# Projection weights in four tensors, with V's 32 bytes further on

### What does this kernel compute?

```python
# 1: a mix of 8 experts, chosen by cond: one 64x64 matrix for each sequence
att = softmax(gelu(gelu(cond @ W0 + b0) @ W1 + b1) @ W2 + b2)
y = einsum('boi,bih->boh', einsum('bk,koi->boi', att, weight), x) + (att @ bias_k)[:, :, None]
# 2: attention with 8 heads of 64, causal, on y
q, k, v = split(y @ w_qkv.T + b_qkv, 3, axis=-1)          # w_qkv: 1536 x 1024
x = x + softmax_attention(q, k, v) @ w_o.T + b_o
# 3, 4: a grouped convolution with 9 taps, then a product with a matrix of signs
x = x + scale * (conv(x, conv_w) + cond @ c_weight.T + fside) @ (2 * kernel - 1)
```

### What was edited?

The weights, which were two tensors (high and low) of 8 chunks x 1536 columns, become four: Q's and K's high and low parts with 1024 columns a chunk, and V's high and low parts with 512. A tensor of 32 bytes a partition, which nothing reads, stands between the two pairs. The filler behind the second stage's tensors grows by 64 bytes, so that y stays where it was modulo 64. Shapes, order and waits of all instructions stay.

```diff
+GRAIN = 8
...
-            w_hi = weights.enter_context(nc.sbuf_tensor("w_hi", [P, HC, QKV], F32R))
-            w_lo = weights.enter_context(nc.sbuf_tensor("w_lo", [P, HC, QKV], F32R))
+            w_hi = [weights.enter_context(nc.sbuf_tensor("wqk_hi", [P, HC, 2 * PART], F32R))]
+            w_lo = [weights.enter_context(nc.sbuf_tensor("wqk_lo", [P, HC, 2 * PART], F32R))]
+            weights.enter_context(nc.sbuf_tensor("grain", [P, GRAIN], F32))
+            w_hi.append(weights.enter_context(nc.sbuf_tensor("wv_hi", [P, HC, PART], F32R)))
+            w_lo.append(weights.enter_context(nc.sbuf_tensor("wv_lo", [P, HC, PART], F32R)))
...
-        sb("weights_rest", [P, 2 * HC * QKV - (2 * HP * HID + 4 * GROUPS * P + 2 * HP * P + 2 * HID)])
+        sb("weights_rest", [P, 2 * HC * QKV + 2 * GRAIN - (2 * HP * HID + 4 * GROUPS * P + 2 * HP * P + 2 * HID)])
...
         def wt_out(w, n):
             f, half = n // 2, n % 2
-            return w[:, 4 * half:4 * half + 4, f * P:(f + 1) * P]
+            part, col = (w[0], f * P) if f < 2 * PART // P else (w[1], f * P - 2 * PART)
+            return part[:, 4 * half:4 * half + 4, col:col + P]
...
-                            for w, y in ((w_hi, y_hi), (w_hi, y_lo), (w_lo, y_hi)):
+                            for w, y in ((w_hi[0], y_hi), (w_hi[0], y_lo), (w_lo[0], y_hi)):
...
-                        for y, w in ((y_hi, w_hi), (y_hi, w_lo), (y_lo, w_hi)):
-                            last = pe.matmul(qkv_ps[e][:, :], y[:, slot, h, e * P:(e + 1) * P], w[:, h, 2 * PART:3 * PART],
+                        for y, w in ((y_hi, w_hi[1]), (y_hi, w_lo[1]), (y_lo, w_hi[1])):
+                            last = pe.matmul(qkv_ps[e][:, :], y[:, slot, h, e * P:(e + 1) * P], w[:, h, :],
                                              start=(n == 0), stop=(n == 3 * HC - 1))
```

### What does the profiler show before the change?

One profiled execution on the slowest core, in us unless ns is written; L12 is line 12 of the kernel. 1 busy time (PEld: TensorE's weight loads), 2 busy tenths in 40 slices (PEclk: granted clock), 3 DMA queues, 4 the chain that ended last, 5 costly groups with the idle time before them and its releaser, 6 DMA issues. The chain is left out here.

```text
span 2353.9 us, 52891 instructions
## 1 busy us (share of the span) xinstructions
PE 2298.1 (98%) x21158; PEld 2034.5 (86%) x21158; DVE 1365.3 (58%) x1982; ACT 367.8 (16%) x620; POOL 608.6 (26%) x405
## 2 busy tenths in 40 slices
PE   6999999999999999999999699999999999999998
PEld 5999898989898989898989488888888888888887
DVE  4345454545454545454546667667766667666664
ACT  3011111111111111111111121111111111111111
POOL 1112121212121212121211233333333333333333
PEclk9999999999999999999999799999999999999999
DMA  6311111111111111111110276555555555555553
GB/s 211 100 48 45 49 47 47 43 51 43 52 43 51 43 52 43 51 43 51 43 51 15 72 211 197 187 182 191 192 190 178 192 192 191 180 191 190 191 184 114
DMA packets 173532, 261.58 MB, mean 111 GB/s; under 512 B 29557, under 2 KB 112501, under 8 KB 173173
## 3 DMA queue, kind: packets, MB, share of 16 engines
q1 hardware_dynamic: 173372, 259.06, 33.8%
HBM read 172.74 MB, written 86.25 MB: 110 GB/s over the span
## 5 line engine op out<-in xcount | busy, mean ns | idle before, releaser
L807 PE MATMUL qkv_ps<-y_hi,w_hi 128*128 128x256 f32 x2048 | 580.0, 283 | 8.5 <-issue 4.7
L807 PE MATMUL qkv_ps<-y_lo,w_hi 128*128 128x256 f32 x2048 | 572.8, 280 | 0.0
L807 PE MATMUL qkv_ps<-y_hi,w_lo 128*128 128x256 f32 x2048 | 571.4, 279 | 0.0
L807 PEld LDWEIGHTS qkv_ps<-y_hi,w_hi 128*128 128x128 f32 x2048 | 384.8, 188 | 19.3 <-issue 9.2
L1201 PE MATMUL ffn_ps<-signs,conv_lo 128*128 128x512 f32 x1024 | 401.4, 392 | 0.0
L1201 PE MATMUL ffn_ps<-signs,conv_hi 128*128 128x512 f32 x1024 | 401.3, 392 | 0.0
L807 PEld LDWEIGHTS qkv_ps<-y_lo,w_hi 128*128 128x128 f32 x2048 | 385.0, 188 | 0.8
L807 PEld LDWEIGHTS qkv_ps<-y_hi,w_lo 128*128 128x128 f32 x2048 | 385.0, 188 | 0.0
L1043 POOL TENSOR_TENSOR win_lo<-win,win_hi 128x1032 fp32r<-128x1032 f32 x64 | 170.1, 2658 | 635.0 <-ACT win_hi L1068 635.0
L413 POOL TENSOR_TENSOR y_lo<-y_sum,y_hi 128x512 fp32r<-128x512 f32 x128 | 162.5, 1291 | 652.5 <-ACT y_hi L479 652.5
L1143 DVE SCALAR_TENSOR_TENSOR result<-ffn_ps,scale_sb,x_res 128x512 f32<-128x512 f32 x128 | 147.3, 1150 | 155.6 <-PE ffn_ps L1201 155.6
(11 more groups left out here) (132 smaller groups left out, 3125.3 us busy)
## 6 DMA issues: line engine op xcount, KB each, us to landing
x_sb<-in_x_dram SPq DMA_DIRECT2D x64, 512.0 KB, 3.1
x_res<-in_x_dram SPq DMA_DIRECT2D x64, 512.0 KB, 4.2
x_d<-x SPq DMA_DIRECT2D x64, 512.0 KB, 3.0
win<-x_d SPq DMA_DIRECT2D x512, 64.0 KB, 2.9
x_res<-x_d SPq DMA_DIRECT2D x64, 512.0 KB, 5.2
out_dram<-result SPq DMA_DIRECT2D x64, 512.0 KB, 3.0
vals_d<-vals SPq DMA_DIRECT2D x64, 256.0 KB, 2.7
vals_in<-vals_d SPq DMA_DIRECT2D x64, 256.0 KB, 3.2
```

What stands on the lines that cost most here:

```text
L807: last = pe.matmul(qkv_ps[i % 2][:, half * 2 * P:(half + 1) * 2 * P], w[:, h, cols], y[:, slot, h, :], start=(n == 0), stop=(n == 3 * HC - 1))
```

### How fast was the old version?

| what | value |
|---|---|
| time, median of 3 runs | 2355.19 us (2355.14 to 2357.5) |
| the profiled execution's own time | 2355.66 us |
| its span | 2353.9 us |
| TensorE busy (PE) | 2298.1 us, 98% |
| VectorE busy (DVE) | 1365.3 us, 58% |
| GpSimd busy (POOL) | 608.6 us, 26% |
| ScalarE busy (ACT) | 367.8 us, 16% |
| PE busy from 600 to 700 us (attention) | 99.21 of 100 us |
| PE busy from 1000 to 1100 us (attention) | 99.17 of 100 us |
| PE busy from 1400 to 1500 us (second stage) | 100.00 of 100 us |
| DMA, GB/s, in those three stretches | 39, 44, 192 |
| granted TensorE clock in those stretches | 1.00 |

### What did the forecast say?

The prediction took TensorE to bound the attention stage; V's 1536 matmuls, each 3.8 to 5.7 ns faster, would save 5.8 to 8.8 us, taken as 7.5 us, giving 2347.7 us, range 2341 to 2356.

### What happened to the run time?

The kernel needs nearly the same time, 0.4% more.

The changed kernel takes 2365.09 us (median of 6 runs, 2362.82 to 2366.35) where the kernel before took 2355.16 us beside it (6 runs, 2353.59 to 2357.5). The ratio is 1.004, with a 95% interval of 1.0027 to 1.0053: it is slower. The profiled execution spans 2364.6 us at a granted clock of 0.991, as before.

A forecast was written before the change was run, and what follows sets the result against it.

The forecast's parts named there:

- TensorE sets the pace, so what its matmuls cost goes nearly whole into the time: Attention stage: TensorE is busy over 99% of every steady stretch, so matmul cost goes nearly whole into the time.
- all of its 7.5 us for V: Attention stage: gain taken for V's 1536 matmuls, from 5.8 to 8.8 us, as not hidden behind another engine.
- V's operands come to match, which is worth 3.8 to 5.7 ns each: V's 512-column matmuls: 233.2 ns while operands differ by 32 bytes modulo 64; matching them saves 3.8 to 5.7 ns each.
- The prediction's two comparisons in the second stage: Matched 512-column matmuls there: feed-forward product 229.4 ns, output projection 227.5 ns, set against V's 233.2 ns.
- Q and K stay mismatched, so nothing moves there: Q's and K's 256-column matmuls, 117.0 ns: short ones may prefer a mismatch, and these stay mismatched.
- The convolution's 120.0 ns: Later stage's 256-column convolutions, taken as matched: 120.0 ns against mismatched Q and K at 117.0 ns.
- The other side: the shorter step of Q's and K's weights might cost 2 ns each, 12.3 us, near 2360 us: Strongest rival, Q's and K's 6144 matmuls: 12.3 us lost, near 2360 us with V's gain; slower given 0.12.
- The difference between the stages might not be alignment, and then nothing moves: Weaker rival: V's gap to the later stage isn't alignment, so time stays; within 0.2% given 0.28.

### Why was the prediction wrong?

The main cause: the filler that the change lengthens moves y, the operand that Q's, K's and V's matmuls share, by 64 bytes, and the spacing from start to start in a stream of matmuls with a weight load each depends on the distance between the addresses of their two operands. Q's and K's 6144 matmuls went from 117.2 to 119.9 ns, 6144 x (119.93 - 117.16) ns = 17.0 us on the engine that sets the pace. With nothing but 64 bytes of filler ahead of y added to the kernel before, they took 119.9 ns and the kernel 2367.75 us, against 2355.58 us beside it; with the weights moved by the same 64 bytes too, they took 117.1 ns and the kernel 2356.14 us.

All kernels side by side; the distance is y's start minus the weights', modulo 512, and ns is the mean from start to start in a stream (for Q and K y moves and the weights are stationary, for V the reverse):

| kernel | Q, K: distance, ns | V: distance, ns | time, us | ratio to before |
|---|---|---|---|---|
| before | 32, 117.2 | 32, 233.1 | 2355.16 | 1 |
| the change | 96, 119.9 | 64, 233.3 | 2365.09 | 1.004 (1.0027 to 1.0053) |
| only the split into four | 32, 117.0 | 32, 233.1 | 2355.8 | 1.0001 (0.9992 to 1.0011) |
| before, y and its neighbours 64 on | 96, 119.9 | 96, 234.1 | 2367.75 | 1.0056 (1.0039 to 1.0073) |
| the change, y 64 further on | 160, 118.4 | 128, 232.7 | 2358.39 | 1.0014 (1.0004 to 1.0023) |
| before, y and weights 64 on | 32, 117.1 | 32, 233.1 | 2356.14 | 1.0003 (0.9994 to 1.0013) |
| before, y alone 64 on | 96, 119.9 | 96, 234.1 | 2368.28 | 1.0057 (1.004 to 1.0073) |
| the change, y back in place | 32, 117.4 | 0, 228.0 | 2351.1 | 0.9978 (0.9969 to 0.9987) |

Point by point:

- *TensorE sets the pace, so what its matmuls cost goes nearly whole into the time.* The first half is right. The second is too strong: of 17.0 us, 9.9 arrived. With slower matmuls TensorE came later to the places where it would have waited: in each step Q and K took 0.50 us more, and the last part of V and the second expert mix, with the waits behind them, 0.25 us less. The idle time ahead of Q's and K's high x high matmuls fell from 8.5 to 3.7 us. The prediction took all of its 7.5 us for V because no other engine would hide the gain; with V's gain alone, 7.7 us on TensorE, 3.6 arrived: that idle time rose from 8.5 to 11.3 us, and Q's and K's spacing from 117.2 to 117.4 ns.
- *V's operands come to match, which is worth 3.8 to 5.7 ns each.* This step failed, though not in its size. It took "both at a multiple of 64" for the match. V at distance 64 runs at 233.3 ns and at 128 at 232.7, no better or hardly better than at 32 (233.1). At distance 0 it runs at 228.0, 5.0 ns less, and that kernel is faster than before by the ratio 0.9978. The prediction's two comparisons in the second stage were one group for it, yet they differ: the output projection, with 226.9 ns on average, has its operands at distance 0 modulo 512, and the product with the signs, with 229.4, has them 192 apart. No run moved that stage's operands, so this fits the distance and is not shown by it.
- *Q and K stay mismatched, so nothing moves there.* This is the step that lost the time: "mismatched" was one class, and y's move by 64 bytes was put at nothing. Distances 32, 96 and 160 are all 32 modulo 64, and the spacing is 117.2, 119.9 and 118.4 ns. The convolution's 120.0 ns, which the prediction set against Q and K as a matched pair, was no such pair: its tensors start 64 bytes apart modulo 512, and its moving operand starts 516 bytes further on from group to group (129 columns) and 4 bytes from its first shift to its second, so that its distance changes from matmul to matmul.
- *The other side: the shorter step of Q's and K's weights might cost 2 ns each, 12.3 us, near 2360 us.* The right instructions, and a price not far from the measured 2.8 ns, but the wrong cause: that this time came near the measured one is luck. With the split alone, steps of 4096 bytes included, the spacing was 117.0 ns and the time 2355.8 us.
- *The difference between the stages might not be alignment, and then nothing moves.* V at distance 0 runs 5.0 ns faster with nothing but addresses changed (the split alone changes nothing), so addresses alone can make a difference of that size.

What the two operands do to each other isn't settled. The Trainium skill, in "TensorE: Matmul & The Clock Gate", section "Step-by-step: what each phase is for", says that loading the next tile's weights "doesn't steal SBUF read bandwidth from the running matmul". By that rule alone the distance between the operands would not matter. Here it does, by 2.8 ns in 117 and 5.0 in 233, and for such a stream the measurement decides; whether the reads of SBUF meet or something else causes it, no run shows. Which power of two counts is open too; 128 is too small, since distances 32 and 160, or 0 and 128, don't give the same spacing.

### What carries over to other kernels?

In a stream of matmuls that each load weights, measure the distance from start to start, not the duration, and look at both operands' addresses relative to each other before moving any tensor, filler included: matching modulo 64 is not enough. Here V's 512-column streams ran best at distance 0 (of 0, 32, 64, 96 and 128), and Q's and K's 256-column ones best at 32 (of 32, 96 and 160). When a change needs a tensor to stay where it was, keep its whole address or move its partner with it; and run the padding alone first, since it can carry an effect of its own.

### What did the runs show of the hardware that was not expected?

- 64 bytes of filler that nothing reads or writes made the kernel 0.56% slower, through the address of one matmul operand; moving the partner operand by the same 64 bytes took it back.
- The distances from start to start repeat in a fixed pattern that depends on the operands' distance. Q's and K's, between 115 and 120 ns before, became 119, 120, 117, 125, 116 and 123 ns; V's, which mostly alternate between 231 or 232 and 235 ns before, settle at 226 to 227 ns at distance 0.
- The step from chunk to chunk of the stationary operand (6144 or 4096 bytes) and the distance from high to low part (49152 or 32768) made no difference: 117.2 and 117.0 ns.
- The clock played no part: the mean granted clock was between 0.989 and 0.991 of full speed in every profiled run, nearly all of each at the upper of the clock's two levels.
